# Cross-attention: one ring of three PSUM banks, and score products for the maxima in pairs over two row groups

**Trace summary.** One profiled execution on the slowest core, in us unless ns is written; L12 is line 12 of the kernel. 1 busy time (PEld: TensorE's weight loads), 2 busy tenths in 40 slices (PEclk: granted clock), 3 DMA queues, 4 the chain that ended last, 5 costly groups with the idle time before them and its releaser, 6 DMA issues. The chain is left out here.

```text
span 2987.4 us, 58598 instructions
## 1 busy us (share of the span) xinstructions
PE 2819.5 (94%) x21160; PEld 2101.7 (70%) x21160; DVE 1943.8 (65%) x4052; ACT 1718.7 (58%) x4055; POOL 322.2 (11%) x392
## 2 busy tenths in 40 slices
PE   7999999999999999999999985996999999999997
PEld 6888888888888888888888873663555555555554
DVE  5665666666666666666666667777666666666662
ACT  4555565555555555555556652662466666666665
POOL 1101002002002002002002004224010100101000
PEclk9999999999999999999999997997799999999998
DMA  2000100100100100100100000002000000000000
GB/s 73 20 23 6 38 5 5 39 4 5 39 4 7 37 4 7 37 4 7 37 5 7 26 5 10 0 0 80 1 24 1 24 24 1 24 24 1 1 1 23
DMA packets 34631, 51.05 MB, mean 17 GB/s; under 512 B 4056, under 2 KB 31072, under 8 KB 32480
## 3 DMA queue, kind: packets, MB, share of 16 engines
q1 hardware_dynamic: 34528, 49.61, 5.1%
HBM read 26.53 MB, written 14.68 MB: 14 GB/s over the span
## 5 line engine op out<-in xcount | busy, mean ns | idle before, releaser
L636 DVE TENSOR_REDUCE mx<-S 128x1 f32<-128x402 f32 x1024 | 572.9, 573 | 406.9 <-PE S L348 404.6
L532 ACT ACTIVATE prob<-S,negm 128x402 f32<-128x402 f32 (+1 forms) x1024 | 605.6, 595 | 249.6 <-DVE negm L639 248.2
L1796 DVE TENSOR_REDUCE ca_mxc<-ca_mb 128x1 f32<-128x402 f32 x1024 | 553.4, 573 | 249.6 <-PE ca_mb L1621 238.2
L439 PE MATMUL tb<-identf,prob 128*128 128x128 f32 (+1 forms) x3328 | 503.4, 274 | 4.8 <-ACT prob L532 4.8
L1621 PE MATMUL ca_mb<-ca_KX,ca_QM 128*128 128x402 f32 x1024 | 423.3, 450 | 48.7 <-DVE ca_mxc L1796 41.2
L439 PEld LDWEIGHTS tb<-identf,prob 128*128 128x128 f32 (+1 forms) x3328 | 407.6, 140 | 83.4 <-issue 24.2
L1732 ACT ACTIVATE ca_pT<-ca_st 128x1024 f32<-128x1024 f32 (+1 forms) x448 | 419.2, 969 | 38.4 <-PE ca_st L1639 36.4
L346 PE MATMUL S<-cTh,qh 128*128 128x402 f32 x1024 | 428.0, 418 | 8.7 <-ACT prob L532 6.6
L540 ACT COPY pT<-tb 128x512 f32<-128x512 f32 (+1 forms) x512 | 215.9, 422 | 378.9 <-PE tb L439 378.9
L645 DVE COPY pT<-tb 128x512 f32<-128x512 f32 x512 | 349.6, 683 | 111.9 <-PE tb L439 111.9
L372 PE MATMUL pO<-pT,V 128*64 128x256 f32 (+1 forms) x3328 | 399.7, 385 | 0.0
(11 more groups left out here) (221 smaller groups left out, 3074.9 us busy)
## 6 DMA issues: line engine op xcount, KB each, us to landing
kv_scratch<-kv SPq DMA_DIRECT2D x8, 1664.0 KB, 6.6
ca_kvb<-kv_scratch SPq DMA_DIRECT2D x8, 1664.0 KB, 7.1
Mr<-M SPq DMA_DIRECT2D x64, 128.0 KB, 2.0
ctx_tok<-in_ctx SPq DMA_DIRECT2D x8, 768.0 KB
out<-xs SPq DMA_DIRECT2D x4, 256.0 KB, 2.3
wq_sb<-in_L_xattn_wq SPq DMA_DIRECT2D x1, 512.0 KB, 3.9
wk_sb<-in_L_xattn_wk SPq DMA_DIRECT2D x1, 512.0 KB, 4.8
wv_sb<-in_L_xattn_wv SPq DMA_DIRECT2D x1, 512.0 KB, 5.1
```

Of the source, the lines that this page charges most:

```text
L439: last = nc.tensor.transpose(tb[g % 2][0:w, i * P:(i + 1) * P], prob[:, k % 2, kt * P:kt * P + w], identf[:])
L532: nc.scalar.activation(prob[:, k % 2, c * CH:c * CH + CH - lo], S[:, c, lo:CH], ACT.Exp, bias=negm[:, k % 2:k % 2 + 1], accum_out=dens[:, ...
L636: nc.vector.reduce_max(mx4[:, k % 2, c:c + 1], S[:, c, 0:CH], AX.X).then_inc(mx_c, 1)
L1796: nc.vector.reduce_max(mxc[:, t % 2, qt, j, c:c + 1], mb[m % 2][:, 0:CH], AX.X).then_inc(m_red, 1)
```

**Old kernel.**

| what | value |
|---|---|
| median of three runs | 2997.02 us |
| the profiled execution's own time | 2989.19 us |
| its span in the profile | 2987.4 us |
| TensorE (PE) busy over the span | 2819.5 us (94%) |
| VectorE (DVE) busy | 1943.8 us (65%) |
| ScalarE (ACT) busy | 1718.7 us (58%) |
| granted TensorE clock, mean | 0.978 |

**Computes.**

```python
h = _ln(x, ln2_g, ln2_b)
q = (h @ ca_wq + ca_bq).reshape(Bx, Lx, H, HD) * scale   # H = 16, HD = 8, Lx = 256
k = (y @ ca_wk + ca_bk).reshape(Bx, Ly, H, HD)           # Ly = 1601
v = (y @ ca_wv + ca_bv).reshape(Bx, Ly, H, HD)
q = _apply_rope(q, cos[:Lx], sin[:Lx])
k = _apply_rope(k, cos[:Ly], sin[:Ly])
a = _attn(q, k, v, causal=False).reshape(Bx, Lx, E)      # softmax over the 1601 keys
x = x + (a @ ca_wo + ca_bo)
```

**Patch.** The two banks of the maxima and the bank of the turns become one ring of three, in which every use, product or turn, takes the next bank and waits for the release of the use three places before. A product of the maxima reads 64 rows instead of 128: the weights `QM` hold heads 0 and 2, or 1 and 3, in one tile, and the product takes rows 0 to 63 or 64 to 127. The products are reordered so that two that follow each other use different halves, and are sent two at a time, four or six in a step and two in the last one, where it was five in a step and two in the last one. The turn moves from the end of a step to between its two halves of key scores, the values are sent in two parts, and ScalarE's and VectorE's orders follow.

```diff
-    BY_DVE = ("O", "P")
-    ITEMS_AT = [(2, 2, 1)] * 6 + [(2, 0, 0)]
+    MAXIMA_AT = [(2, 0, 2, 0, 0), (2, 0, 2, 0, 2)] * 3 + [(2, 0, 0, 0, 0)]
...
+    AT_RING = {u: i for i, u in enumerate(RING)}
+    BY_DVE = ("M", "O", "P")
...
+    NRING = 3
...
-        QM = sb("QM", [P, 2, HG, LQ], F32R)
+        QM = sb("QM", [P, 2, 2, LQ], F32R)
...
-        mb = [ctx.enter_context(nc.psum_tensor(f"{name}_mb{i}", [P, 512], F32)) for i in range(2)]
+        ring = [ctx.enter_context(nc.psum_tensor(f"{name}_ring{i}", [P, 512], F32)) for i in range(NRING)]
...
-        pX = ctx.enter_context(nc.psum_tensor(f"{name}_pX", [P, 512], F32))
...
+        def head_of(m):
+            return m // (NCH * HG), m // HG % NCH, m % 2 * 2 + m // 2 % 2
...
+            def take(use):
+                i = AT_RING[use]
+                if i >= NRING:
+                    before = RING[i - NRING]
+                    if before[0] in BY_DVE:
+                        pe.wait_ge(r_dve, DVE_DONE[before])
+                    else:
+                        pe.wait_ge(r_act, ACT_DONE[before])
+                return bank(use)
...
-                    if at >= 2:
-                        pe.wait_ge(m_red, at - 1)
-                    nc.tensor.matmul(mb[m % 2][:, 0:CH], QM[:, t % 2, j, qt * P:(qt + 1) * P],
-                                     KX[:, t % G1, CSTART[c]:CSTART[c] + CH], start=True, stop=True).then_inc(m_mm, 1)
+                    to = take(("M", t, m))
+                    rows = slice(64 * (j // 2), 64 * (j // 2) + 64)
+                    nc.tensor.matmul(to[:, 0:CH], QM[rows, t % 2, j % 2, qt * P:(qt + 1) * P],
+                                     KX[rows, t % G1, CSTART[c]:CSTART[c] + CH], start=True, stop=True).then_inc(r_mm, 1)
...
-                    max_items(s + 2, items_of(kp, 0))
...
+                    maxima_products(s + 2, maxima_at(kp, 0))
+                    if s >= 0:
                         key_scores(nt, nk, 0)
...
+                    maxima_products(s + 2, maxima_at(kp, 1))
                     if kp == 0:
                         turn_queries(s + 1, "S")
                     if 1 <= kp <= 4:
                         turn_keys(s + 3, kp - 1)
                     if kp == 5:
                         turn_queries(s + 3, "Q")
+                    if kp == 2 and closes(s):
+                        turn_output(s - 1)
+                    if s >= 0:
+                        key_scores(nt, nk, 1)
+                    maxima_products(s + 2, maxima_at(kp, 2))
+                    values(s, kp, 0)
+                    maxima_products(s + 2, maxima_at(kp, 3))
+                    values(s, kp, 1)
+                    maxima_products(s + 2, maxima_at(kp, 4))
+                    if kp == 0 and s >= 1:
+                        turn_values(s - 1)
+                    if kp == 3 and closes(s):
+                        project_output(s - 1)
...
+                    probabilities(s, kp, 1)
+                    if kp == 0:
+                        shifted_copy(s + 1)
+                    if 1 <= kp <= 4:
+                        keys_copy(s + 3, kp - 1)
+                    if kp == 5:
+                        queries_copy(s + 3)
+                    if kp == 2 and closes(s):
                         output_copy(s - 1)
-                queries_copy(s + 3)
```

More of the change, by code:

```diff
@@ L1433, in kw @@
         return LAST if kt == KT - 1 else P
[L1437 to L1451, removed]
@@ L1452, in cross_attention, with maxima_at @@
-    PX_AT = {u: i for i, u in enumerate(PX_ORDER)}
-    BY_DVE = ("O", "P")
-    ITEMS_AT = [(2, 2, 1)] * 6 + [(2, 0, 0)]
-    def items_of(kp, place):
-        first = sum(sum(x) for x in ITEMS_AT[:kp]) + sum(ITEMS_AT[kp][:place])
-        return range(first, first + ITEMS_AT[kp][place])
+    MAXIMA_AT = [(2, 0, 2, 0, 0), (2, 0, 2, 0, 2)] * 3 + [(2, 0, 0, 0, 0)]
+    def maxima_at(kp, place):
+        first = sum(sum(n) for n in MAXIMA_AT[:kp]) + sum(MAXIMA_AT[kp][:place])
+        return range(first, first + MAXIMA_AT[kp][place])
@@ new lines, in closes @@
+    def closes(s):
+        return s >= 1 and (s - 1) % G1 == G1 - 1
+    RING = []
+    for s in range(-3, TASKS):
+        for kp in range(KP):
+            for place in range(5):
+                if 0 <= s + 2 < TASKS:
+                    RING += [("M", s + 2, m) for m in maxima_at(kp, place)]
+                if place == 1 and kp == 0 and 0 <= s + 1:
+                    RING += [("S", s + 1)] * (s + 1 < TASKS)
+                if place == 1 and 1 <= kp <= 4 and s + 3 < TASKS:
+                    RING.append(("K", s + 3, kp - 1))
+                if place == 1 and kp == 5 and s + 3 < TASKS:
+                    RING.append(("Q", s + 3))
+                if place == 4 and kp == 0 and s >= 1:
+                    RING.append(("O", s - 1))
+                if place == 1 and kp == 2 and closes(s):
+                    RING.append(("A", s - 1))
+                if place == 4 and kp == 3 and closes(s):
+                    RING.append(("P", s - 1))
@@ L1460, in cross_attention @@
+    RING += [("O", TASKS - 1), ("A", TASKS - 1), ("P", TASKS - 1)]
+    AT_RING = {u: i for i, u in enumerate(RING)}
+    BY_DVE = ("M", "O", "P")
+    DVE_DONE = {u: sum(v[0] in BY_DVE for v in RING[:i + 1]) for i, u in enumerate(RING)}
+    ACT_DONE = {u: i + 1 - DVE_DONE[u] for i, u in enumerate(RING)}
+    NRING = 3
     with ExitStack() as ctx:
@@ L1488, in cross_attention @@
                 nc, ctx, name, xs, *norm, w, b, consts["rope"], identf, q_hi, q_lo, None,
-                [st[0][:, 0:512], st[0][:, 512:1024], st[1][:, 0:512], st[1][:, 512:1024]], [mb[0], mb[1], pO])
+                [st[0][:, 0:512], st[0][:, 512:1024], st[1][:, 0:512], st[1][:, 512:1024]], [ring[0], ring[1], pO])
         c_in, kv_free = sem("c_in"), sem("kv_free")
         kv_in = [sem(f"kv_in{i}") for i in range(2)]
-        blank, clear, k_hi, k_ready, q_split, v_ready = sem("blank"), sem("clear"), sem("k_hi"), sem("keys_ready"), sem("q_split"), sem("v_ready")
-        x_mm, x_act, x_dve = sem("x_mm"), sem("x_act"), sem("x_dve")
-        m_mm, m_red, m_neg = sem("m_mm"), sem("m_red"), sem("m_neg")
+        blank, clear, k_hi, keys_ready, q_split, v_ready = sem("blank"), sem("clear"), sem("k_hi"), sem("keys_ready"), sem("q_split"), sem("v_ready")
+        r_mm, r_act, r_dve, m_neg = sem("r_mm"), sem("r_act"), sem("r_dve"), sem("m_neg")
         st_mm, ex, pv, o_ev = sem("st_mm"), sem("ex"), sem("pv"), sem("o_ev")
@@ L1500, in half, with bank, filled @@
             return (t * KP + kp) * 2 + hp
+        def head_of(m):
+            return m // (NCH * HG), m // HG % NCH, m % 2 * 2 + m // 2 % 2
+        def bank(use):
+            return ring[AT_RING[use] % NRING]
+        def filled(use):
+            return AT_RING[use] + 1
         @block.sync
@@ L1523, in keys @@
                 if hb >= 2:
-                    pool.wait_ge(x_mm, PX_AT["K3", 2 * (hb - 2) + 1] + 1)
+                    pool.wait_ge(r_mm, filled(("K", 2 * (hb - 2) + 1, 3)))
                 for lo in (1, 1 + HD1):
@@ L1529, in keys @@
                 nc.gpsimd.tensor_tensor(ksrc[:, slot, :, :, 1 + 2 * HD1:1 + 3 * HD1], k,
-                                        ksrc[:, slot, :, :, 1:1 + HD1], ALU.subtract).then_inc(k_ready, 1)
+                                        ksrc[:, slot, :, :, 1:1 + HD1], ALU.subtract).then_inc(keys_ready, 1)
             def queries(bb):
@@ L1534, in queries @@
                 if bb >= 2:
-                    pool.wait_ge(x_mm, PX_AT["S", 4 * (bb - 2) + 3] + 1)
+                    pool.wait_ge(r_mm, filled(("S", 4 * (bb - 2) + 3)))
                 for lo, part in ((1, q_hi), (1 + HD1, q_lo), (1 + 2 * HD1, q_hi)):
@@ L1587, in turn_keys @@
                     return
-                fill((f"K{i}", t))
-                pe.wait_ge(k_ready, t // 2 + 1)
+                pe.wait_ge(keys_ready, t // 2 + 1)
+                to = take(("K", t, i))
                 for n, kt in enumerate(range(TG * i, min(TG * i + TG, KT))):
                     wd = kw(kt)
-                    last = nc.tensor.transpose(pX[:, n * P:n * P + wd],
+                    last = nc.tensor.transpose(to[:, n * P:n * P + wd],
                                                ksrc[0:wd, t // 2 % 2, kt, t % 2 * HG:t % 2 * HG + HG, :].rearrange("p j r -> p (j r)"),
                                                identf[0:wd, 0:wd])
-                last.then_inc(x_mm, 1)
+                last.then_inc(r_mm, 1)
             def turn_queries(t, what):
@@ L1599, in turn_queries @@
                     return
-                fill((what, t))
                 if what == "Q":
@@ L1604, in turn_queries, with maxima_products @@
                     pe.wait_ge(m_neg, t + 1)
-                g = t % G1
+                to, g = take((what, t)), t % G1
                 for qt in range(QT):
-                    last = nc.tensor.transpose(pX[:, qt * P:(qt + 1) * P],
+                    last = nc.tensor.transpose(to[:, qt * P:(qt + 1) * P],
```

(122 more changed lines are left out.)

**Effect.** The edit cost 8.4% of the run time.

The changed kernel takes 3244.88 us (median of four runs, 3224.63 to 3266.67), the kernel before 2994.34 us (2990.71 to 2997.74): a ratio of 1.084, 95% interval 1.077 to 1.091. The profiled execution took 3224.63 us, its span is 3222.8 us.

The account below looks back on a forecast made before the run. TensorE was taken to set the cross-attention's pace: 5.4 us a task saved by overlapped pairs, less 2.1 us and 0.8 us of waits, net 2.5 us; thirty steps give 75 us, from 2997 to about 2922 us, range 2885 to 2962.

Parts of the forecast that it names:

- TensorE sets the pace: In the steady cross-attention TensorE was taken as the limit, busy for 333.6 of 350 us.
- products in different row groups overlap: In the cross-attention, a pair of maxima products over two groups of 64 rows should cost about one product, some 0.35 us.
- a task of 26.1 us: Cross-attention task time in the kernel before, from 857 reductions of the maxima in 700 us, 32 a task.
- a product of 0.44 us: Duration taken for one product of the maxima, part of the forecast wait at the shared banks.
- a saving of 0.34 us for a pair: TensorE time saved by each overlapped pair of maxima products; 16 pairs save 5.4 us a task.
- forecast saving of 2.5 us a task: Net cross-attention gain after waits; over thirty steps with both maxima and scores, 75 us.
- Its way to the slower side: Maxima products in 64-row groups don't overlap, TensorE saves nothing, waits cost 2.1 us: about 3060 us; chance of slower 0.09.
- The 0.69 us read off the kernel before: Time two maxima products were taken to hold the array one after the other, 2503.01 to 2503.70.
- The wait at the shared banks: After every odd step, TensorE idle about 0.7 us for a bank, three times a task, 2.1 us.
- VectorE, as forecast, is not the limit: VectorE's maxima reductions, 18.3 us a task, were said not to be reached at 23.6 us a task.
- the range: Predicted time of the whole changed kernel: 2922 us, between 2885 and 2962, chance of faster 0.86.

**Why the prediction was wrong.**

The main cause: with products of 64 rows in place of 128, the chip grants TensorE about half its clock through most of the cross-attention, 0.60 in the mean of a steady stretch of 550 us where it was 1.00. With the same ring and order but products of 128 rows, the kernel took 2966.78 us at a granted clock of 0.98; the changed kernel takes 3244.88 us. With only the 64-row products put into the kernel before, it took 3424.61 us at 0.52. Of the two levels, 1.2 and 2.4 GHz, the slow one is what runs when the row shows 0.50.

- That TensorE sets the pace was right, and it is why the clock counts so much: two of the seven steps of a task take 7.52 us at the full clock and 12.61 us at half.
- That products in different row groups overlap was right: two take 0.44 us at the full clock, as one does. The Trainium skill, "TensorE: Matmul & The Clock Gate", section "Why this matters for your kernels", says that products of few rows, put into distinct row groups, run concurrently. These rows agree.
- The step that failed: the prediction took all its durations (a task of 26.1 us, a product of 0.44 us, a saving of 0.34 us for a pair) from the kernel before at a granted clock of 1.00 and carried them, unsaid, into a kernel whose products fill half the rows. There the clock was 0.60 and a task took 35.2 us, so that a forecast saving of 2.5 us a task became a loss of 9.0 us. Its way to the slower side was that row groups of 64 do not overlap; they do, and the overlap was not what hurt. With 64-row products that went one after the other the kernel took 3461.58 us at 0.50. The strongest way to the slower side was the clock.
- The saving of a pair was mis-sized: 0.34 us was forecast and 0.17 us found, 0.38 us held by an overlapped pair against 0.55 us one after the other at the full clock. The 0.69 us read off the kernel before as the work of two products held some 0.14 us of waiting for a bank as well. The second product needs the bank that the last of three reductions frees at 2503.26 (2501.57 plus 1.69); so the two weight loads of the pair are spread over 0.49 us. With 128 rows in the new ring, where the banks were free, two take 0.30 us (third line):

```profile
2501.57 1.69 DVE L1796 TENSOR_REDUCE ca_mxc<-ca_mb 128x1 f32<-128x402 f32 x3 [1.04 <-PE ca_mb L1621]
...
2503.01 0.49 PEld L1621 LDWEIGHTS ca_mb<-ca_KX,ca_QM 128*128 128x128 f32 x2
```

```profile
2508.11 0.30 PEld L1643 LDWEIGHTS ca_ring<-ca_KX,ca_QM 128*128 128x128 f32 x2
```

- The wait at the shared banks, forecast at 0.7 us after every odd step, is there with 0.45 us of idle TensorE at the full clock. VectorE, as forecast, is not the limit: it is busy for 273.52 of 550 us.
- Had the clock held, the sum would have come out in the range: 8.10 less 7.52 us, for the ten products of two steps, is 1.9 us for the 32 of a task, some 56 us for thirty tasks, about 2940 us. Reckoned from the run with 128 rows in the same ring and order (2966.78 us, two steps in 8.06 us), it is about 2915 us. Both are estimates from stretches at the full clock, no run shows them.

The kernel before gives a mixed sign of this. Its last product of the maxima starts at 2906.84. Then TensorE waits for ScalarE (0.54 us at 2908.84), and from 2910 to 2920 us the granted clock is 0.50 while TensorE reads as busy; the timeline shows the value products going from 1.07 to 1.94 us. But from 2921 to 2940 us, still without a product of the maxima, the clock is at 1.00:

```profile
2910.00:2920.00 10.00, 9.31 (x72) 4.20 (x72) 0.28 (x2) 5.98 (x7) 0.00 (x0) 0.50 0.01 2
...
2921.00:2940.00 19.00, 17.20 (x226) 8.39 (x214) 0.50 (x3) 17.12 (x21) 0.00 (x0) 1.00 0.01 2
```

```profile
2904.72 1.07 PE L1656 MATMUL ca_pO<-ca_pT,ca_V 128*32 128x256 f32 x16
...
2915.42 1.94 PE L1656 MATMUL ca_pO<-ca_pT,ca_V 128*32 128x256 f32 x16
```

The kernel with 64-row products one after the other shows the same at its end: the clock is 0.50 as long as these products run (the last one starts at 3377.35) and for some ten microseconds more, then 1.00, with one short fall after that:

```profile
3340.00:3377.00 37.00, 36.00 (x211) 16.23 (x203) 17.97 (x38) 14.17 (x18) 0.00 (x0) 0.50 0.00 0
...
3389.00:3398.00 9.00, 7.05 (x94) 3.56 (x90) 0.00 (x0) 7.96 (x11) 0.00 (x0) 1.00 0.01 2
```

So it is not the lack of full-row products as such that holds the clock down: with none at all it comes back after some ten microseconds, and with 64-row products in their place it stays mostly low. In this kernel the rows of zeros were no pure waste, since with them the clock stood near 1.00. Sending each 64-row pair twice brought 150 us back, to 3094.89 us, at a granted clock of 0.93.

What stays open: why the granted clock of the changed kernel goes up and down between the two levels, with runs from 3224.63 to 3266.67 us, and why the 64-row products cost more in the old order (3424.61 us, clock 0.52) than in the new. No run separates a 64-row product from its 64-row weight load, and what the chip goes by when it sets the clock is not shown.

**What to carry to other kernels.**

Where TensorE sets the pace and has its full clock, a change that takes rows away from its products can lose the clock, and then the other work on it slows down too: here two steps took 12.61 us in place of 7.52 us. So a forecast from durations at one clock should say so, and give the time at the other clock as a way of being wrong. The narrow run settles it: the 64-row products alone, put into the kernel before, would have shown the loss (3424.61 us) ahead of the rest of the change. A stretch that merely lacks the work is no substitute; at the end of the kernel before, such a stretch showed both clocks. And a duration taken from one start to the next holds waits: look at the weight loads and the reductions beside it.

**What the runs showed of the hardware.**

TensorE's clock fell without idle time to speak of. In the changed kernel it fell at about 2302.7 us after ten microseconds at 1.00 in which TensorE was busy for 8.98 of 9.90 us; its longest wait there was 0.5 us, for a bank (0.9 us for a weight load). For the next 112 us it stayed at 0.50, with TensorE busy for 109.33 us:

```profile
2292.80:2302.70 9.90, 8.98 (x83) 5.13 (x86) 7.09 (x14) 5.61 (x8) 0.00 (x0) 1.00 0.01 2
2303.00:2415.00 112.00, 109.33 (x611) 52.42 (x603) 49.84 (x104) 48.47 (x72) 10.41 (x12) 0.50 0.05 16
```

With 64-row products one after the other TensorE was busy for 538.25 of 550 us at a granted clock of 0.50, and with the 64-row products alone in the kernel before for 548.66 of 550 us at 0.52. The Trainium skill, "TensorE: Matmul & The Clock Gate", has the two levels of the clock, 1.2 and 2.4 GHz, in its section "What's actually happening", and in "Why this matters for your kernels" it warns of idle gaps between bursts of products. The two levels agree with the rows; idle gaps don't explain this fall, and there the measurement decides. The waits of TensorE's products in the changed kernel from 2300 to 3050 us (total, times, longest):

```profile
PE ca_ring L1644 <- DVE ca_mxc L1821: 22.3, 59, 0.5
...
PE ca_st L1662 <- ACT ca_pT L1756: 5.4, 23, 0.3
```

Nor did zeros in the weights lower it: in the kernel before, 96 of 128 rows of each product of the maxima multiply by zero, and the granted clock stood at 1.00.
